# Moving the first loads, exponentials and weight halves of a stage into the stage before it, in a two-layer graph network

**Profiler page.** One profiled execution on the slowest core, in us unless ns is written; L12 is line 12 of the kernel. 1 busy time (PEld: TensorE's weight loads), 2 busy tenths in 40 slices (PEclk: granted clock), 3 DMA queues, 4 the chain that ended last, 5 costly groups with the idle time before them and its releaser, 6 DMA issues. The chain is left out here.

```text
span 2471.1 us, 39581 instructions
## 1 busy us (share of the span) xinstructions
PE 2270.1 (92%) x10986; PEld 1458.9 (59%) x10986; DVE 1925.7 (78%) x4510; ACT 1451.9 (59%) x3901; POOL 1125.4 (46%) x897
## 2 busy tenths in 40 slices
PE   5999898979699999999997999999999997988767
PEld 3574344645466666666664666666666664655534
DVE  6464664765589999999996999999999993578774
ACT  1120222322488888888886888888888882111621
POOL 6777340000166666666653666666666650021000
PEclk9998999999799999999998999999999998998888
DMA  8000132042265555555554555444444432022001
GB/s 259 2 2 1 25 68 83 16 76 81 75 164 160 160 159 159 160 159 159 158 140 107 115 113 113 99 97 94 98 96 95 97 70 66 1 38 47 1 0 42
DMA packets 281709, 225.95 MB, mean 91 GB/s; under 512 B 181349, under 2 KB 225123, under 8 KB 281625
## 3 DMA queue, kind: packets, MB, share of 16 engines
q0 software_dynamic: 157760, 135.99, 21.8%
q1 hardware_dynamic: 121802, 82.53, 14.7%
q10 hardware_dynamic: 2063, 6.40, 0.9%
HBM read 203.63 MB, written 62.11 MB: 108 GB/s over the span
## 5 line engine op out<-in xcount | busy, mean ns | idle before, releaser
L2232 PE MATMUL pey<-W2Ev,erT 128*125 128x512 f16 x2040 | 468.9, 379 | 0.0
L2232 PE MATMUL pey<-W2Ek,erT 128*125 128x512 f16 x2040 | 468.1, 379 | 0.0
L1963 POOL DMA_INDIRECT hg<-hidden_k,srci x170 | 213.2, 1254 | 364.6 <-POOLq L84 311.6
L2232 PEld LDWEIGHTS pey<-W2Ev,erT 128*125 128x125 f16 x2040 | 272.8, 136 | 136.2 <-issue 0.4
L2232 PEld LDWEIGHTS pey<-W2Ek,erT 128*125 128x125 f16 x2040 | 272.5, 136 | 136.4 <-DVE erT L2003 0.2
L1963 POOL DMA_INDIRECT hg<-hidden_v,srci x170 | 209.5, 1233 | 239.8 <-DVE ehs L1992 226.5
L1992 DVE TENSOR_TENSOR ehs<-peh,hg 125x512 f32<-125x512 f32 x340 | 235.1, 691 | 80.2 <-PE peh L2214 71.8
L2144 ACT ACTIVATE esq<-ehs 125x512 f32<-125x512 f32 x340 | 214.2, 630 | 137.6 <-DVE ehs L1992 137.5
L1970 POOL DMA_INDIRECT eqg<-queries,dsti x170 | 206.0, 1212 | 160.9 <-DVE logits L2035 159.7
L1976 POOL DMA_INDIRECT aggregate<-etot,scati x170 | 232.3, 1366 | 69.8 <-issue 52.0
L2155 ACT ACTIVATE er<-pet,edge_bev,edge_gv 128x125 f32<-128x125 f32 x680 | 251.3, 448 | 0.1
(11 more groups left out here) (454 smaller groups left out, 4071.5 us busy)
## 6 DMA issues: line engine op xcount, KB each, us to landing
ef<-in_edge_attr SPq DMA_DIRECT2D x340, 64.0 KB, 4.0
edr<-in_dst SPq DMA_DIRECT2D x170, 61.0 KB
counts<-shared ACTq DMA_DIRECT2D x1, 3750.0 KB, 13.2
aggregate<-shared SPq DMA_DIRECT2D x1, 2937.0 KB, 21.6
shared<-counts SPq DMA_DIRECT2D x10, 273.4 KB
counts<-cnum,cidx POOLq DMA_INDIRECT x170, 2.6
hg<-hidden_k,srci POOLq DMA_INDIRECT x170, 5.7
eqg<-queries,dsti POOLq DMA_INDIRECT x170, 5.4
```

Source lines behind the costliest of these rows:

```text
L1963: g.indirect_dma_start(out=hg[:, u % RB, :], out_offset=None, in_=tab[mode][:, :], in_offset=bass.IndirectOffsetOnAxis(ap=env.srci[:, c:c ...
L2232: last = pe.matmul(py[u % 2][0:P, :], rT[:, u % RB, r, sl(k)], W2[:, w2, k, :], start=(k == 0 and r == w2), stop=(k == KC - 1 and r == 1))
```

**Timings so far.**

| | before |
|---|---|
| median of 3 runs | 2475.56 us (2469.96 to 2477.5) |
| profiled execution | 2472.81 us, span 2471.1 us |
| PE busy | 2270.1 us (92%) |
| PE in the 40 slices, within the two edge passes | 9 tenths or more of every slice that has no seam |
| DVE busy | 1925.7 us (78%) |
| ACT busy | 1451.9 us (59%) |
| POOL busy | 1125.4 us (46%) |
| gathers of queries in the first pass | 1212 ns of POOL each, 5.4 us from issue to landing |

**Reference program.**

```python
def _mlp(x, W1, b1, g, be, W2, b2):
    hdn = x @ W1 + b1
    hdn = _ln(hdn) * g + be
    hdn = jax.nn.relu(hdn)
    return hdn @ W2 + b2
...
src, dst = (edge_index[0], edge_index[1])
kv_in = jnp.concatenate([h[src], edge_feat], axis=-1)
k = _mlp(kv_in, hk_W1, hk_b1, hk_g, hk_be, hk_W2, hk_b2).reshape(-1, NH, HEAD)
v = _mlp(kv_in, hv_W1, hv_b1, hv_g, hv_be, hv_W2, hv_b2).reshape(-1, NH, HEAD)
q = _mlp(h, hq_W1, hq_b1, hq_g, hq_be, hq_W2, hq_b2).reshape(-1, NH, HEAD)
logits = jnp.sum(q[dst] * k, axis=-1) / np.float32(np.sqrt(HEAD))
mx = jax.ops.segment_max(logits, dst, num_segments=N)
ex = jnp.exp(logits - mx[dst])
den = jax.ops.segment_sum(ex, dst, num_segments=N)
alpha = ex / den[dst]
m = alpha[..., None] * v
out = jax.ops.segment_sum(m, dst, num_segments=N).reshape(N, OUT)
...
qkv = (x @ W_qkv.T).reshape(B, N, 3, H, E)
```

**Change tried.** The buffers of edge features and of hidden rows move out of `edge_pass` into a new `EdgeInputs`, which is kept over both passes. `node_tables` now issues the first four loads and gathers of the first pass, and the end of the first pass issues those of the second. Three of the four parts of the exponentials, and two of their low halves, are made at the end of the first pass; the second pass makes the rest in its first two steps. The halves of the key and value weights of the attention are made in steps 172 to 176 of the second pass.

```diff
@@ SecondAttention.dve @@
         s, X, BO, ahead = self.s, self.env.X, self.w.bias, self.ahead
-        for k in range(KC):
-            for n in "kv":
-                self.split[n].low(dve, k)
         dve.memset(self.v[:, :, :, :], 1.0).then_inc(s["ones"], 1)
@@ SecondAttention.act @@
         s, ahead = self.s, self.ahead
-        act.wait_ge(self.env.sem("mix_kv_weights"), 16 * 3)
-        for k in range(KC):
-            for n in "kv":
-                self.split[n].high(act, k)
         act.wait_ge(self.env.sem("mix_other_weights"), 64 * 2)
@@ node_tables @@

-def node_tables(env, weights, w, tab, dst, piece_rows):
+def node_tables(env, weights, w, tab, dst, piece_rows, inputs):

@@ node_tables, SyncE, and a new GpSimd program @@
                         sp.dma_start(tab["q"][sl(t), :], row[:, n % 4, :]).then_inc(slot[n % 4], 16)
+                    if n == 2 * T:
+                        for c in range(RB):
+                            inputs.load(sp, c)
                 for i in range(4):
                     sp.wait_ge(slot[i], 16 * len(range(i, 3 * T, 4)))
+
+            @block.gpsimd
+            def _(g):
+                for i in range(4):
+                    g.wait_ge(slot[i], 16 * len(range(i, T, 4)))
+                for c in range(RB):
+                    inputs.gather(g, "k", c)

@@ new, and edge_pass @@

-def edge_pass(env, mode, edge_attr, tab, dst, agg, peaks, ahead=None):
+class EdgeInputs:
+
+    def __init__(self, env, keep, edge_attr, tab):
+        self.env, self.edge_attr, self.tab = env, edge_attr, tab
+        self.attr, self.hidden = keep("ef", [EF, RB, 128]), keep("hg", [P, RB, D])
+        self.attr_loaded, self.gathered = ([env.sem(f"edge_{n}{i}") for i in range(UN)] for n in ("attr_loaded", "hidden_gathered"))
+
+    def load(self, sp, c):
+        sp.dma_start(self.attr[:, c % RB, :], self.edge_attr[c, :, :]).then_inc(self.attr_loaded[c % UN], 16)
+
+    def gather(self, g, mode, c):
+        g.indirect_dma_start(out=self.hidden[:, c % RB, :], out_offset=None, in_=self.tab[mode][:, :],
+                             in_offset=bass.IndirectOffsetOnAxis(ap=self.env.srci[:, c:c + 1], axis=0)).then_inc(self.gathered[c % UN], 16)
+
+
+def same_place(c):
+    return CH - 1 - (CH - 1 - c) % RB
+
+
+def edge_pass(env, mode, inputs, tab, dst, agg, peaks, ahead=None):

@@ edge_pass @@
     ring = lambda n: [env.sem(f"edge_{n}{i}") for i in range(UN)]
-    ef_in, g_in, q_in, d_in, sc_out = ring("attr_loaded"), ring("hidden_gathered"), ring("q_gathered"), ring("dst_loaded"), ring("scattered")
+    ef_in, g_in, q_in, d_in, sc_out = inputs.attr_loaded, inputs.gathered, ring("q_gathered"), ring("dst_loaded"), ring("scattered")
     uses = [len(range(u, CH, UN)) for u in range(UN)]
@@ edge_pass @@
         sb = lambda n, sh, d=F32: env.sb(ctx, n, sh, d)
-        ef = sb("ef", [EF, RB, 128])
+        ef, hg = inputs.attr, inputs.hidden
         efT = sb("efT", [128, 2, 2, P], F16)
-        hg = sb("hg", [P, RB, D])
         hs = sb("ehs", [P, 2, D])
@@ edge_pass, SyncE @@
                         ahead.start(sp, c // 16, c // 16 + 1)
-                    if c < CH:
-                        if c >= RB:
-                            sp.wait_ge(f["efT_lo"], b + c - RB + 1)
-                        sp.dma_start(ef[:, c % RB, :], edge_attr[c, :, :]).then_inc(ef_in[c % UN], 16)
+                    if RB <= c < CH:
+                        sp.wait_ge(f["efT_lo"], b + c - RB + 1)
+                        inputs.load(sp, c)
+                    if not V and c >= CH and c - CH < RB:
+                        sp.wait_ge(f["efT_lo"], same_place(c - CH) + 1)
+                        inputs.load(sp, c - CH)
                     x = c - LATE
@@ edge_pass, GpSimd @@
                 for c in range(CH + LAG):
-                    if c < CH:
-                        u = c % UN
-                        if c >= RB:
-                            g.wait_ge(f["hs"], b + c - RB + 1)
-                        g.indirect_dma_start(out=hg[:, u % RB, :], out_offset=None, in_=tab[mode][:, :],
-                                             in_offset=bass.IndirectOffsetOnAxis(ap=env.srci[:, c:c + 1], axis=0))\
-                         .then_inc(g_in[u], 16)
+                    if RB <= c < CH:
+                        g.wait_ge(f["hs"], b + c - RB + 1)
+                        inputs.gather(g, mode, c)
+                    if not V and c >= CH and c - CH < RB:
+                        g.wait_ge(f["hs"], same_place(c - CH) + 1)
+                        inputs.gather(g, "v", c - CH)
                     x = c - LATE
@@ edge_pass, VectorE @@

-                def weights_low():
-                    for q, cs in enumerate(WEIGHT_PARTS):
+                def weights_low(parts):
+                    for q in parts:
+                        cs = WEIGHT_PARTS[q]
                         dve.wait_ge(f["piece_hi"], q + 1)
@@ edge_pass, VectorE, step @@
                     if V and static and c == 1:
-                        weights_low()
+                        weights_low((0, 3))
+                    if not V and static and c in (CH + 5, CH + 6):
+                        weights_low((c - CH - 4,))
+                    if V and static and 0 <= c - CH - 3 < KC:
+                        ahead.halves_of["k"].low(dve, c - CH - 3)
+                        ahead.halves_of["v"].low(dve, c - CH - 3)
                     if not V and (not static or 0 <= c - 6 < CH):
@@ edge_pass, ScalarE @@

-                def weights_exp():
-                    for q, cs in enumerate(WEIGHT_PARTS):
+                def weights_exp(parts):
+                    for q in parts:
+                        cs = WEIGHT_PARTS[q]
                         act.activation(env.L[:, cs], env.L[:, cs], ACT.Exp).then_inc(f["piece_exp"], 1)
-                    for q, cs in enumerate(WEIGHT_PARTS):
+                    for q in parts:
+                        cs = WEIGHT_PARTS[q]
                         act.wait_ge(f["piece_exp"], q + 1)
                         act.activation(env.LP[:, 0, cs], env.L[:, cs], ACT.Copy, scale=UP).then_inc(f["piece_hi"], 1)

-                if V:
-                    weights_exp()
                 act.wait_ge(f["eps"], ci + 1)
@@ edge_pass, ScalarE, step @@
                         copy_ef(*at(j, u, 1))
+                    if V and static and c == 0:
+                        weights_exp((3,))
+                    if not V and static and c == CH + 2:
+                        act.wait_ge(f["piece_sub"], 17)
+                        weights_exp((0, 1, 2))
+                    if V and static and 0 <= c - CH - 2 < KC:
+                        if c == CH + 2:
+                            act.wait_ge(ahead.env.sem("mix_kv_weights"), 16 * 3)
+                        ahead.halves_of["k"].high(act, c - CH - 2)
+                        ahead.halves_of["v"].high(act, c - CH - 2)
                     if not static or c < CH:
@@ build @@
                 env.G, env.BE = ({e: keep(n + e, [128, KC]) for e in "kv"} for n in ("edge_g", "edge_be"))
-                node_tables(env, tab_w, L1, tab, a["dst"], piece_rows)
+                inputs = EdgeInputs(env, keep, a["edge_attr_128"], tab)
+                node_tables(env, tab_w, L1, tab, a["dst"], piece_rows, inputs)
                 left.close()
                 env.retire("tab_", "ffn_", "half_")
-                edge_pass(env, "k", a["edge_attr_128"], tab, a["dst"], agg, peaks)
+                edge_pass(env, "k", inputs, tab, a["dst"], agg, peaks)
                 mix_w = mix_weights(env, left, a["L1_mix_W_qkv"], a["L1_mix_W_proj"], a["L1_mix_b_proj"], "left", True)
-                edge_pass(env, "v", a["edge_attr_128"], tab, a["dst"], agg, peaks, mix_w)
+                edge_pass(env, "v", inputs, tab, a["dst"], agg, peaks, mix_w)
             env.retire("edge_")
```

More of the change, by code:

```diff
@@ L506, in dve_k @@
         kf, kn, v, ks, elu, ahead = self.kf, self.kn, self.v, self.ks, self.elu, self.ahead
-        if self.split:
-            for k in range(KC):
-                for n in "kv":
-                    self.split[n].low(dve, k)
         dve.memset(v[:, :, :, :], 1.0).then_inc(s["mix_ones"], 1)
@@ L588, in act @@
         b = T * call
-        if self.split:
-            act.wait_ge(s["mix_kv_weights"], 16 * 3)
-            for k in range(KC):
-                for n in "kv":
-                    self.split[n].high(act, k)
         act.wait_ge(s["mix_ones"], 2 * call + 1)
```

**Estimate beforehand.** TensorE was taken to bound both edge passes, so the change could act only at three seams where it starves. Net gains of 3.3 us (second) and 4.2 us (third) with the first's 4 us sum to 11.5 us: 2464 us, range 2456 to 2470.

**Outcome.** Change in run time: -0.39%.

The changed kernel takes 2464.24 us (median of 5 runs, 2460.69 to 2466.96) against 2475.56 us before. The medians differ by 11.3 us; the ratio is 0.9961, 95% interval 0.9948 to 0.9974, which is 0.4% faster, or 9.7 us (6.4 to 12.9). The profiled execution of the changed kernel, the slowest of its five, took 2466.96 us with a span of 2465.2 us, so the two profiled executions differ by only 5.9 us; the table shows why. W2 is the second weight matrix of `_mlp`, an addition of hidden rows is VectorE's `ehs`, and a weighing is its `ewv`. Each stretch runs between two landmarks that both traces have (us).

A forecast was written before the change was run, and what follows sets the result against it.

The forecast's parts named there:

- The seams: Three places where TensorE starves, at the starts of the first pass, second pass and attention; together 11.5 us saved.
- First seam: First pass's start: first addition held by the gather; with inputs in place about 2.3 us instead of 6.5, 4 us saved.
- Second seam: Second pass's start: first copy waits behind table load, exponentials and copies; about 6.4 us go, net 3.3 us after give-back.
- The give-back at the first pass's end: First pass's end: two low halves cost 1.6 us, query gathers behind the new gathers an estimated 1 to 2 us.
- that is about even: Second pass's ramp: one exponential and two table loads remain, but fewer low halves delay the second addition; put at no net change.
- a possible small extra: Second pass's ramp: a warmer TensorE could add a little; no size given.
- Third seam: Attention's start: TensorE waits for weight halves; moving them saves 5.0 us, about 0.8 given back at ScalarE's last totals, net 4.2.
- The strongest way to no gain: First pass's end: last five query gathers each slip about 2.5 us, lengthening the pass by 12 us: about 2475 us.

**Why the prediction came true, and where its steps missed.**

**The main cause.** Three stages began with work that TensorE had to wait for, and the change put that work under the stage before. With the change the first pass's first addition comes 2.4 us after its start instead of 6.4, the second pass's 2.4 instead of 8.8, and the attention's first product 0.02 us after its start instead of 5.0. With all the moved work put back and only the new places of the buffers kept, the kernel took 2474.56 us against 2476.54 for the kernel before in the same runs (ratio 0.9993, interval 0.9984 to 1.0002), so the new places show no gain of their own, and by that interval at most 4 us; the moved work carries the rest.

**The time.** 2464 us were forecast and 2464.24 measured, but two errors of opposite sign lie in that. The seams gave more than the 11.5 us of the sum, 14.0 us in the profiled pair. The medians moved by 11.3 us, and the interval of the ratio is 6.4 to 12.9 us. In the profiled pair the untouched head was 4.5 us slower and the stretch behind the seams 3.9 us. Over all seven traces of this study the head took 528.6 to 533.1 us and that stretch 404.2 to 408.4 us, whatever was changed, and the profile of the kernel before happens to be near the low end of both. In the pieces that were compared, TensorE's granted clock differs. The windows view shows the piece of the attention in which 12 products of the same shapes took 3.75 us before and 5.07 us changed (columns: stretch, us, busy time and count of each engine, granted clock, DMA share, GB/s), first of the kernel before, then of the changed one:

```profile
2163.90:2168.60 4.70, 4.67 (x18) 3.19 (x19) 4.10 (x8) 1.01 (x2) 0.00 (x0) 0.69 0.00 2
```

```profile
2155.40:2161.40 6.00, 6.00 (x19) 3.71 (x20) 4.07 (x9) 1.22 (x2) 0.00 (x0) 0.54 0.02 4
```

The clock has two levels, 1.2 and 2.4 GHz; 0.54 means almost all of that stretch at the lower one. These products are 1.3 of the 3.9 us; not every piece was followed so far. The changed kernel's fastest and slowest timed executions go the same way: 2460.69 us at a mean granted clock of 0.962, 2466.96 us at 0.958. That this alone makes the 3 us between the seams and the medians is likely and not shown.

The other runs bear the seams out. For each kernel, the table sets the four stretches of the seams together, from its one trace, beside its median, both as us below the kernel before (for the medians, the kernel before in the same runs):

| kernel | seams | median |
|---|---|---|
| changed | 14.0 | 11.3 |
| changed, weight halves put back | 8.1 | 9.1 |
| changed, exponentials put back | 5.9 | 6.5 |
| changed, loads and gathers put back | 7.8 | 6.9 |
| changed, new gathers behind the queries' | 14.4 | 13.9 |
| changed, all moved work put back | 0.4 | 2.0 |

In the last five the two agree within 1.6 us. The changed kernel's own gap is the largest, so its 11.3 us is probably low, and that 2464.24 us lies so near the forecast is luck.

**First seam: right.** The forecast was 4 us, for a first addition that follows the pass's start as closely as the second pass's addition follows its first copy. Measured were 4.0 us to the first product with W2 in the changed kernel's trace (17.1 us before, 13.0 changed). In three other runs with the early loads that stretch took 13.9 or 14.0 us, because the clock stayed at half to its end (0.50 behind the first addition, against 0.66 in the changed kernel), so the seam is worth 3.1 to 4.0 us.

**Second seam: right in its parts, wrong in one size.** Forecast 3.3 us net, measured 4.8. Taking the table load, the exponentials and their copies out of the way of the first copy of edge features was to give 6.4 us, and it did (first addition 2.4 us after the start instead of 8.8). The give-back at the first pass's end was forecast at 2.6 to 3.6 us, for two low halves of the edge weights that now lie there and for query gathers that wait behind the new ones, and came to 3.7, of these two kinds: with the new gathers issued behind the queries' the end shrank by 2.3 us and the kernel took 2461.35 us, and with each pass gathering for itself it shrank by 2.1 us. The failed step is the rest of the ramp, where one exponential and two table loads that stay were to be made up by fewer low halves: "that is about even", put at nothing. From the first addition to the first product with W2 it took 12.97 us before and 10.85 changed, 2.1 us less: the second addition comes 2.5 us after the first instead of 3.9, since only two low halves lie between them, and TensorE's full clock came back within the ramp (granted clock 0.67 over this stretch, 0.50 before). VectorE's second addition before, and the changed kernel's with TensorE's first product with W2:

```profile
1323.88 0.69 DVE L1992 TENSOR_TENSOR ehs<-peh,hg 125x512 f32<-125x512 f32 x1
```

```profile
1320.13 0.69 DVE L2005 TENSOR_TENSOR ehs<-peh,hg 125x512 f32<-125x512 f32 x1
...
1328.46 2.80 PE L2261 MATMUL pey<-W2Ev,erT 128*125 128x512 f16 x12
```

Two runs take the two apart. With the exponentials and low halves put back the additions were 3.9 us apart again, but the clock rose within the stretch (0.65) and it took 12.06 us. With the new gathers behind the queries' the additions were 2.5 us apart, but the clock stayed at the lower level (0.50) and it took 11.76 us. So 0.9 us of the 2.1 are the clock, which the prediction named as a possible small extra, and 1.2 us are the low halves.

Also, one table load remained in the ramp and not two: the exponential table was loaded at the first pass's end and was still there. The Trainium skill ("ScalarE: Activation LUTs", section "Table sets: the hidden batching unit") has functions loaded as named sets, so that a load is due only when the set changes; the trace agrees, with a load of 1.28 us at 1300.97, none ahead of the last exponential at 1315.76, and the next at 1319.08, ahead of the square root.

The two moves in this seam need each other. With only the loads and gathers ahead, the exponentials held the first addition at 8.8 us; with only the exponentials moved, the gather held it at 6.4; with both it is 2.4.

**Third seam: right, but the price was not paid.** 5.0 us were forecast for the weight halves and 0.8 us to be given back where they delay ScalarE's last totals. From the last weighing to the attention's first product it took 17.1 us before, 12.0 changed, and 17.0 with the halves put back: 5 us, and nothing given back. In the changed kernel's timeline ScalarE makes halves between two of its totals, where it waited 0.87 us for TensorE before:

```profile
2040.59 0.18 ACT L2189 ACTIVATE etot<-ped 125x16 f32<-125x16 f32 x1
2040.65 0.63 ACT L161 ACTIVATE mixk_w<-mixk_w 128x512 f16<-128x512 f32 x1
...
2041.17 0.63 ACT L161 ACTIVATE mixv_w<-mixv_w 128x512 f16<-128x512 f32 x1
...
2041.69 0.60 ACT L2188 ACTIVATE etot<-peo 125x512 f32<-125x512 f32 x1
```

Its last total ends 4.05 us after the last weighing starts, against 4.25 before.

**The strongest way to no gain** that the prediction named, the last five query gathers slipping by 2.5 us each and the first pass growing by 12 us, is of the right kind, but the slips do not add up: the last product of queries comes 16.0 us after the last addition instead of 13.9, 2.1 us in all, as each gather waits behind one new one while the products queue up anyway.

**What to carry to other kernels.**

Where a stage begins behind several preparations at once (a load, a gather, an exponential, a split of weights), moving all but one of them under the stage before gains only up to the one that is left: find each by the wait that ends last, and move them together. Prefetches for the next stage belong behind the last issue that the present stage needs on the same engine, if they still land in time; here their order alone was worth 2 us, and the last of them, issued 7.1 us before the stage began, held nothing up. And a gain of less than half a per cent is read stretch by stretch between landmarks, since untouched stretches moved by 4 us from one execution to the next.

**What the runs showed of the hardware.**

The same ramp can get TensorE's full clock back within it, or stay at the lower level to its end. The windows view of the second pass's ramp, from its start to its first product with W2, of the changed kernel and then of the run with the new gathers behind the queries':

```profile
1315.25:1328.46 13.21, 8.44 (x28) 4.19 (x28) 7.96 (x20) 10.46 (x28) 5.39 (x4) 0.64 0.37 86
```

```profile
1310.10:1324.20 14.10, 9.96 (x27) 5.36 (x28) 8.46 (x20) 11.31 (x30) 5.39 (x4) 0.50 0.38 94
```

The same work took 0.9 us more at a granted clock of 0.50 than at 0.64, more than the 0.6 us by which that run missed its expected stretch.

A change of ScalarE's table cost 1.28 us and hardly more: in the changed kernel the instruction ahead of the load ended at 1319.06, and the square root started at 1320.37. The Trainium skill ("ScalarE: Activation LUTs", section "What ACT_TABLE_LOAD costs") puts a change at about 2.66 us with a drain; here the measurement decides, and the gap is 1.31 us.
